# Pre-norm graph attention: bias tiles of odd index stored in head 0 instead of made and stored in head 1

## Chip, cores and metric

One core of a Trainium2 chip. The metric is the device time of one execution in microseconds (us), on the slowest core, which here is the only one. Lower is better.

## What is computed

`x` is 2048 x 256, `adj` is 2048 x 2048 (under 1% of its entries are not zero), the projections are 256 x 2048 and `Wout` is 2048 x 256. There are 8 heads of width 256.

```python
h = relu(layernorm(x))
q, k, v = [(h @ W).reshape(8, 2048, 256) for W in (Wq, Wk, Wv)]
a = einsum('hnd,hmd->hnm', q, k) / 16
a = a + adj + adj
mask = adj == 0
a = where(mask, 0, softmax(where(mask, -1e6, a)))
out = einsum('hnm,hmd->hnd', a, v).transpose(1, 0, 2).reshape(2048, 2048) @ Wout
return x + out
```

The bias, 2 x adj with a very low value where adj is zero, is the same for all heads.

## The kernel before, in words

**Staging.** All products are made with float16 pairs: a value is a high part plus a low part (ScalarE makes the high one, VectorE or GpSimd subtracts for the low one), and TensorE adds high x high, high x low and low x high. A head h works on 256 rows of h, since the reshape cuts rows into heads. Its stages: q and k (L413 to L415), v and v folded with the head's slice of Wout into `vw` (L413 to L427), and then 16 tiles of 128 rows.

**One tile t.** TensorE makes the scores, 128 x 2048, in the four banks of `work` (L483 to L485). VectorE adds `bias[u]` (u is t modulo 2) in two halves into `a[u]` and takes the row maximum (L978), and writes a shift (L986). ScalarE takes the exponential in place (L615), and copies it to the float16 `p_hi` (L626). `p_lo[u]` is `a - p_hi`: by GpSimd in head 0 (`lo_part`, L338), by VectorE in all others (L995). SP's queue then turns `p_hi` (L212) and `p_lo` (L217) by DMA transposes into `pT[u]`. TensorE multiplies by `vw` (`apply`, L494 and L497) into `yps[u]`, and VectorE adds that, divided by the row's sum, to `y` (L1011, L1014). `p_hi` is one buffer. TensorE's order is scores of t + 2, then `apply` of t.

**Order by hand.** Every engine's order is written out, with counting semaphores between them. `two_tiles(kind, h, i)` on ScalarE and VectorE is the body of the loops over pairs of tiles. Before the change `kind` is "first" (head 0), "second" (head 1), "third" (heads 2 to 6) or "last" (head 7).

**The bias before the change.** A bias tile takes a load of 1 MB of `adj` into `raw[u]` (L606, from ScalarE's queue), a mask by VectorE (L915 in head 0, L920 in head 1), a scaling from `raw[u]` into `bias[u]` (L595 on ScalarE; L323 on GpSimd for the first three tiles), and the combination of both in `bias[u]` by VectorE (L930). Head 0 does this for all 16 tiles, since it needs them. GpSimd stores the eight even tiles (u = 0) to `bias_dram` in head 0 (`store_bias`, L329); tile 2c + 2's store stands in GpSimd's order between `lo_part` of tile 2c and that of tile 2c + 1. The odd tiles (u = 1) are not stored in head 0. Head 1 loads the even tiles back (`load_bias`, L629), makes the odd ones once more with eight further loads, masks, scalings and combinations, and stores these. Heads 2 to 7 load all 16 tiles. In head 0 ScalarE waits ahead of a scaling into `bias[0]` until the last store from `bias[0]` has landed (L591); `bias[1]` has no such wait in head 0, and one in head 1 (L593).

**GpSimd's other work.** `row_scales(g)` (L281 to L300) makes the layer norm's factors for the next head's rows and waits for VectorE's row statistics (L818). In head 0 it stands behind `two_tiles(0)`. `load_x` (L306) and `load_wo` (L313) load the next head's inputs. At the end of a head ScalarE squares Wout's slice (`wo_square`, L563) and TensorE sums the squares (L398) before it goes on.

Of the kernel before, what the change touches and what calls it, by code (L numbers as in the profile page):

```python
# [6 lines left out]
def preln_graph_attention(nc, x, adj, wq, wk, wv, wout, out):  # L7
# [8 lines left out]
    H = wq.shape[1] // D  # L16
# [35 lines left out]
    with ctx:  # L52
# [215 lines left out]
        def _(pool):  # L268
# [71 lines left out]
            def two_tiles(c):  # L340

                lo_part(c, 0)
                store_bias(c + 1, 0, 2 * c + 3)
                lo_part(c, 1)

# [4 lines left out]
            store_bias(0, 0, 1)  # L350
            scale_adj(2)
# [10 lines left out]
            store_bias(0, 1, T + 1)  # L362
            load_x(2)
            row_scales(2)
            with pool.Fori(1, 6) as c:
                store_bias(c, 1, T + c + 1)
            load_wo(2)
            for c in range(6, T // 2):
                store_bias(c, 1, T + c + 1)

            with pool.Fori(3, H) as g:
                load_x(g)
                row_scales(g)
                load_wo(g)
# [169 lines left out]
        def _(act):  # L544
# [36 lines left out]
            def bias_tile(h, c, u):  # L581

                t = 2 * c + u
                if h == 0:
                    loads, made = c, t
                    act.wait_ge(raw_loaded[u], 16 * c + 16)
                else:
                    act.wait_ge(raw_loaded[u], 16 * (T // 2 + c) + 16)
                if not (isinstance(c, int) and c == 0 and h == 0):
                    if u == 0:  # L590
                        act.wait_ge(bias_stored[0], 16 * c)  # L591
                    elif h == 1 and not (isinstance(c, int) and c == 0):
                        act.wait_ge(bias_stored[1], 16 * c)  # L593
                    act.wait_ge(bias_used, T * h + t - 1)
# [4 lines left out]
            def load_raw(h, c, u, gone):  # L599
# [59 lines left out]
            def bias_before(kind, s, i, u):  # L659

                if kind == "first" and not (isinstance(s, int) and s == T - 1):
                    bias_tile(0, i + u + 1, 1 - u)
                if kind == "second" and u == 0:
                    bias_tile(1, i + 1, 1)

            def bias_after(kind, i, u):

                end = isinstance(i, int) and i == T // 2 - 2
                if kind == "first":
                    if end and u == 0:  # L670
                        act.wait_ge(bias_stored[0], 16 * (T // 2))
                        load_bias(0, 0)
                elif kind == "second":
                    if u == 0:
                        load_bias(0 if end else i + 2, 0)
                    elif end:
                        act.wait_ge(bias_stored[1], 16 * (T // 2))
                        load_bias(0, 1)
# [3 lines left out]
            def raw_after(kind, i, u):  # L682
                if kind == "first":

                    c, v, tile = i + u + 2, 1 - u, 2 * i + u + 5
                    if not isinstance(i, int) or tile < T:
                        load_raw(0, c, v, tile - 1)
                    elif tile == T + 1:
                        load_raw(1, 0, 1, T)
                elif kind == "second" and u == 1:  # L690
                    if not isinstance(i, int) or i < T // 2 - 2:
                        load_raw(1, i + 2, 1, T + i + 2)
# [10 lines left out]
            def start_head(kind, h):  # L703
                if kind == "second":
                    units_qk_pair(h, 0)
                    bias_tile(1, 0, 1)
                    with act.Fori(1, CP) as cp:
                        units_qk_pair(h, cp)
                    load_raw(1, 1, 1, T + 1)
                else:  # L710
                    units_qk(h)
# [8 lines left out]
                if kind != "second":  # L720
                    load_bias(1, 1)
# [61 lines left out]
            load_raw(0, 2, 0, 3)  # L783
            head("first", 0)
            start_head("second", 1)
            head("second", 1)
            start_head("third", 2)
            with act.Fori(2, H - 1) as h:
# [364 lines left out]
```

## Time and profile before

| | us |
|---|---|
| median of three runs | 1821.16 |
| lowest, highest of them | 1811.89, 1822.8 |
| profiled execution | 1817.23 |
| its span | 1815.7 |
| TensorE busy in it | 1702.8 (94%) |
| VectorE, ScalarE, GpSimd busy | 1154.4, 818.1, 140.8 |

How to read it: PE is TensorE, PEld its weight loads, DVE VectorE, ACT ScalarE, POOL GpSimd, SP SyncE; a q behind a name means the engine's sequencer or queue. A line of the windows view has a stretch from the span's start, its length, each engine's busy time with its count of instructions (PE, PEld, DVE, ACT, POOL), then the TensorE clock granted as a share of full speed, the mean busy share of the 16 DMA engines, and what they moved in GB/s. That share can read above 1 where packets of several queues overlap. A line of the timeline has start, duration, engine, line, operation, tiles, and in brackets how long the engine idled ahead of it and what ended that. In a line of waits, the engine named first waited for the second; total, times and longest. "DMA to landing" is the time from a transfer's issue until its semaphore is complete.

### The profile page before, as it was taken

The page shows a single profiled execution, that of the slowest core. Times are in us where ns is not written, and L with a number is a line of the kernel's source. Part 1 is how long each engine was busy: PE and PEld are TensorE (multiplying, and loading weights), DVE is VectorE, ACT ScalarE, POOL GpSimd, SP SyncE. Part 2 cuts the span into 40 slices and gives each one's busy share as a digit, 9 for nine tenths or more (in the row PEclk, how much of TensorE's full clock was granted, in tenths as well). Part 3 has the DMA queues.
Part 4 walks back from the last instruction along what each step waited for, and adds up shares of the span by engine and source line. Part 5 has one row for each costly group of instructions (what it writes and reads, how often), then busy time and mean ns, then how long its engine had stood idle before and what let it go on. Part 6 is the DMA issues. An engine that isn't in the chain of part 4 may idle for free.

```text
span 1815.7 us, 30311 instructions
## 1 busy us (share of the span) xinstructions
PE 1702.8 (94%) x10264; PEld 1013.7 (56%) x10264; DVE 1154.4 (64%) x2033; ACT 818.1 (45%) x858; POOL 140.8 (8%) x154
## 2 busy tenths in 40 slices
PE   5766999999999999999999999999999999999997
PEld 4533456645566555755567455664557655575554
DVE  5865886678756666466665566546665666646664
ACT  7344774546634444334344343343433534434432
POOL 1334442000000000000000000000000000000000
PEclk9887999999999999999999999999999999999999
DMA  6166985399935788158861778428882488816885
GB/s 243 70 133 185 234 225 131 90 220 255 263 83 131 204 211 210 41 139 209 210 159 41 184 202 221 109 75 197 215 210 66 123 192 218 209 44 148 224 215 118
DMA packets 568433, 302.28 MB, mean 166 GB/s; under 512 B 542912, under 2 KB 545472, under 8 KB 549952
## 3 DMA queue, kind: packets, MB, share of 16 engines
q1 hardware_dynamic: 546336, 149.19, 41.4%
q10 hardware_dynamic: 17856, 130.03, 20.8%
q0 software_dynamic: 4192, 22.55, 3.7%
q14 instruction: 36, 0.29, 0.1%
q8 instruction: 13, 0.21, 0.0%
HBM read 146.80 MB, written 18.87 MB: 91 GB/s over the span
## 4 chain that ended last, share of the span: by engine, by line
PE 74%; DMA 9%; issue 6%; DVE 5%; ACT 3%; POOL 2%; DVEq 0%; ACTq 0%; POOLq 0%; SPq 0%
PE yps L494 19%; PE yps L497 9%; PE work L483 9%; PE work L485 9%; PE work L484 9%; DMA pT<-p_sp 8%; PE work L413 4%; PE work L414 4%; PE work L415 4%; PE work L425 2%; PE work L426 2%; PE work L427 2%; DVE p_sp L995 1%; ACT p_sp L626 1%; ACT a L615 1%
## 5 line engine op out<-in xcount | busy, mean ns | idle before, releaser
L494 PE MATMUL yps<-vw,pT 128*128 128x512 f16 x2048 | 681.4, 384 | 54.2 <-DMA pT<-p_sp 54.2
L497 PE MATMUL yps<-vw,pT 128*128 128x256 f16 x2016 | 555.2, 275 | 0.0
L615 ACT ACTIVATE a<-a,shift,kappa 128x2048 f32<-128x2048 f32 x128 | 268.1, 2094 | 578.9 <-DVE shift L986 578.9
L978 DVE CUSTOM_DVE_ANT_0 a<-work,bias 128x1024 f32<-128x1024 f32 x256 | 311.3, 1224 | 291.2 <-PE work L485 253.6
L483 PE MATMUL work<-kT,qT 128*128 128x512 f16 x1024 | 388.9, 380 | 6.6 <-DVE half_max L978 6.6
L484 PE MATMUL work<-kT,qT 128*128 128x512 f16 x1024 | 388.7, 380 | 0.0
L485 PE MATMUL work<-kT,qT 128*128 128x512 f16 x1024 | 388.6, 379 | 0.0
L494 PEld LDWEIGHTS yps<-vw,pT 128*128 128x128 f16 x2048 | 202.3, 99 | 307.2 <-issue 69.5
L626 ACT ACTIVATE p_sp<-a 128x2048 f16<-128x2048 f32 x128 | 244.6, 1911 | 79.4 <-DMA pT<-p_sp 49.1
L995 DVE TENSOR_TENSOR p_sp<-a,p_sp 128x2048 f16<-128x2048 f32 x112 | 256.1, 2286 | 4.2 <-ACT p_sp L626 1.2
L497 PEld LDWEIGHTS yps<-vw,pT 128*128 128x128 f16 x2016 | 199.3, 99 | 34.1
L483 PEld LDWEIGHTS work<-kT,qT 128*128 (+1 forms) x1024 | 100.3, 98 | 130.3 <-issue 11.3
L485 PEld LDWEIGHTS work<-kT,qT 128*128 (+1 forms) x1024 | 100.4, 98 | 121.3 <-issue 0.8
L484 PEld LDWEIGHTS work<-kT,qT 128*128 (+1 forms) x1024 | 100.3, 98 | 107.3 <-issue 0.6
L1011 DVE SCALAR_TENSOR_TENSOR y<-yps,rdenom,y 128x256 f32 (+1 forms) x128 | 61.9, 484 | 140.4 <-PE yps L497 132.4
L595 ACT ACTIVATE bias<-raw,s_bias 128x2048 f32<-128x2048 f32 x21 | 84.8, 4040 | 33.4 <-DMA raw<-in_adj_dram 22.6
L611 ACT ACTIVATE vT<-work 128x512 f16<-128x512 f32 x64 | 37.3, 595 | 98.8 <-PE work L415 98.7
L611 ACT ACTIVATE qT<-work 128x512 f32 (+1 forms) x64 | 38.0, 597 | 90.3 <-PE work L415 90.2
L425 PE MATMUL work<-wo,vT 128*128 128x256 f16 x256 | 70.9, 277 | 8.1 <-DVE wo L866 8.1
L413 PE MATMUL work<-xT,wq_hi 128*128 128x256 f16 x256 | 73.5, 287 | 4.6 <-issue 3.9
L415 PE MATMUL work<-xT,wq_lo 128*128 128x256 f16 x256 | 73.5, 287 | 0.0
L414 PE MATMUL work<-xT,wq_hi 128*128 128x256 f16 x256 | 73.5, 287 | 0.0
(114 smaller groups left out, 1784.3 us busy)
## 6 DMA issues: line engine op xcount, KB each, us to landing
bias<-bias_dram ACTq DMA_DIRECT2D x104, 1024.0 KB, 5.0
raw<-in_adj_dram ACTq DMA_DIRECT2D x20, 1024.0 KB, 5.4
bias_dram<-bias POOLq DMA_DIRECT2D x16, 1024.0 KB, 5.3
raw<-in_adj_dram SPq DMA_DIRECT2D x4, 1024.0 KB, 8.4
pT<-p_sp SPq DMA_TRANSPOSE x256, 4.7
vw<-in_L_gnn_Wq_dram SPq DMA_DIRECT2D x4, 512.0 KB, 6.7
a<-in_L_gnn_Wk_dram SPq DMA_DIRECT2D x4, 512.0 KB, 9.9
pT<-in_L_gnn_Wv_dram SPq DMA_DIRECT2D x4, 512.0 KB, 13.3
```

Source lines behind the costliest of these rows:

```text
L413: pe.matmul(o, hi, xT[:, 0, :, k, :], start=(k == 0), stop=False)
L414: pe.matmul(o, hi, xT[:, 1, :, k, :], start=False, stop=False)
L415: last = pe.matmul(o, lo, xT[:, 0, :, k, :], start=False, stop=(k == KC - 1))
L483: pe.matmul(work[:, b, :], hi, kT[:, 0, k, cols], start=(k == 0), stop=False)
L484: pe.matmul(work[:, b, :], hi, kT[:, 1, k, cols], start=False, stop=False)
L485: last = pe.matmul(work[:, b, :], lo, kT[:, 0, k, cols], start=False, stop=(k == KC - 1))
L494: pe.matmul(yps[:, u, :], pT[:, u, 0, m, :], vw[:, m, :, :].rearrange("p s d -> p (s d)"), start=(m == 0), stop=False)
L497: last = pe.matmul(yps[:, u, D:2 * D], pT[:, u, 1, m, :], vw[:, m, 0, :], start=False, stop=(m == T - 1))
L615: act.activation(a[:, u, :], a[:, u, :], ACT.Exp, bias=shift[:, u:u + 1], scale=kappa[:, 0:1], accum_out=row_sum[:, u:u + 1])
L626: act.activation(p_hi, a[:, u, :], ACT.Copy).then_inc(p_hi_ready, 1)
L978: dve.tensor_tensor_reduce(a[:, u, cols], work[:, 2 * half:2 * half + 2, :].rearrange("p b n -> p (b n)"), bias[:, u, cols], 1.0, MASKED, ...
L995: dve.tensor_tensor(p_lo[u], a[:, u, :], p_hi, ALU.subtract).then_inc(p_split, 1)
```

## The change

All 16 bias tiles are stored to `bias_dram` in head 0, and head 1 loads all of them, as the heads behind it do. "second" is gone: heads 1 to 6 are one kind, "next". GpSimd issues the odd tiles' stores behind `lo_part` of the odd tiles; ScalarE waits ahead of a scaling into `bias[1]` for the last store from it, and at the end of head 0 for the last odd store before it loads bias tile 1.

```diff
@@ gpsimd
             def two_tiles(c):
-
                 lo_part(c, 0)
                 store_bias(c + 1, 0, 2 * c + 3)
                 lo_part(c, 1)
+                store_bias(c + 1, 1, 2 * c + 4)
...
             store_bias(0, 0, 1)
+            store_bias(0, 1, 2)
             scale_adj(2)
...
-            store_bias(0, 1, T + 1)
-            load_x(2)
-            row_scales(2)
-            with pool.Fori(1, 6) as c:
-                store_bias(c, 1, T + c + 1)
-            load_wo(2)
-            for c in range(6, T // 2):
-                store_bias(c, 1, T + c + 1)
-
-            with pool.Fori(3, H) as g:
+            with pool.Fori(2, H) as g:
@@ scalar
-            def bias_tile(h, c, u):
-
+            def bias_tile(c, u):
                 t = 2 * c + u
...
+                act.wait_ge(raw_loaded[u], 16 * c + 16)
+                if not (isinstance(c, int) and c == 0):
+
+                    act.wait_ge(bias_stored[u], 16 * c)
+                    act.wait_ge(bias_used, t - 1)
...
             def bias_before(kind, s, i, u):
 
                 if kind == "first" and not (isinstance(s, int) and s == T - 1):
-                    bias_tile(0, i + u + 1, 1 - u)
-                if kind == "second" and u == 0:
-                    bias_tile(1, i + 1, 1)
+                    bias_tile(i + u + 1, 1 - u)
 
             def bias_after(kind, i, u):
 
                 end = isinstance(i, int) and i == T // 2 - 2
                 if kind == "first":
-                    if end and u == 0:
-                        act.wait_ge(bias_stored[0], 16 * (T // 2))
-                        load_bias(0, 0)
-                elif kind == "second":
-                    if u == 0:
-                        load_bias(0 if end else i + 2, 0)
-                    elif end:
-                        act.wait_ge(bias_stored[1], 16 * (T // 2))
-                        load_bias(0, 1)
+                    if end:
+                        act.wait_ge(bias_stored[u], 16 * (T // 2))
+                        load_bias(0, u)
...
             def start_head(kind, h):
-                if kind == "second":
-                    units_qk_pair(h, 0)
-                    bias_tile(1, 0, 1)
-                    with act.Fori(1, CP) as cp:
-                        units_qk_pair(h, cp)
-                    load_raw(1, 1, 1, T + 1)
-                else:
-                    units_qk(h)
+                units_qk(h)
...
-                if kind != "second":
-                    load_bias(1, 1)
+                load_bias(1, 1)
@@ vector
-                elif kind == "second":
-                    if u == 0:
-                        dve.wait_ge(bias_loaded[0], 16 * i + 16)
-                    else:
-                        dve.wait_ge(bias_made, T + i + 1)
-                    if isinstance(t, int):
+                else:
+                    dve.wait_ge(bias_loaded[u], 16 * (T // 2) * (h - 1) + 16 * i + 16)
+                    if isinstance(h, int) and h == 1 and isinstance(t, int):
                         dve.wait_ge(p_split, T + t - 1)
-                else:
-                    dve.wait_ge(bias_loaded[u], 16 * (T // 2) * (h - 1 - u) + 16 * i + 16)
...
             def start_head(kind, h):
-                if kind == "second":
-                    mask_tile(1, 0, 1)
-                    bias_tile(1, 0, 1)
                 units_qk(h)
...
-                    adj = kind == "first" and not (isinstance(t, int) and t == T - 3) or kind == "second" and u == 0
+                    adj = kind == "first" and not (isinstance(t, int) and t == T - 3)
...
-            start_head("second", 1)
-            head("second", 1)
-            start_head("third", 2)
-            with dve.Fori(2, H - 1) as h:
-                head("third", h)
-                start_head("third", h + 1)
+            start_head("next", 1)
+            with dve.Fori(1, H - 1) as h:
+                head("next", h)
+                start_head("next", h + 1)
             head("last", H - 1)
```

ScalarE's `load_raw` and its end (`head`, `start_head`) are cut in the same way.

## Rows read from the trace of the kernel before

**Rows 1.** Part 1 of the page, the whole span.

```profile
PE 1702.8 (94%) x10264; PEld 1013.7 (56%) x10264; DVE 1154.4 (64%) x2033; ACT 818.1 (45%) x858; POOL 140.8 (8%) x154
```

**Rows 2.** Windows of heads 1, 2 and 4, and the sum over heads 1 to 6.

```profile
285.46:506.07 220.61, 212.91 (x1282) 126.19 (x1282) 158.04 (x255) 120.15 (x109) 12.46 (x21) 0.98 0.75 191
506.07:718.93 212.86, 210.44 (x1282) 126.07 (x1282) 131.53 (x239) 88.65 (x101) 4.05 (x12) 0.99 0.66 162
...
934.65:1152.18 217.53, 211.62 (x1282) 126.13 (x1282) 131.16 (x239) 88.65 (x102) 4.02 (x12) 0.98 0.63 158
...
sum 1297.74, PE 1266.13 PEld 756.51 DVE 814.20 ACT 563.39 POOL 32.57; mean PE 211.02 PEld 126.09 DVE 135.70 ACT 93.90 POOL 5.43
```

**Rows 3.** Windows, loops over tiles of heads 0, 1 and 2.

```profile
190.00:274.00 84.00, 78.69 (x419) 41.23 (x417) 73.69 (x126) 63.53 (x41) 36.81 (x13) 0.98 0.95 238
385.00:490.00 105.00, 103.83 (x556) 54.03 (x555) 79.17 (x128) 62.85 (x46) 3.42 (x6) 1.00 0.99 251
600.00:705.00 105.00, 105.00 (x570) 55.48 (x568) 68.61 (x126) 44.15 (x42) 0.82 (x1) 1.00 0.83 205
```

**Rows 4.** TensorE's waits, 60 to 290 us: total, times, longest.

```profile
PE yps L494 <- DMA pT<-p_sp: 34.5, 4, 17.3
PE sums L398 <- ACT wo L563: 1.8, 1, 1.8
```

**Rows 5.** Timeline of TensorE in head 0: start, us, what.

```profile
199.04 0.38 PE L494 MATMUL yps<-vw,pT 128*128 128x512 f16 x1
...
204.24 0.38 PE L483 MATMUL work<-kT,qT 128*128 128x512 f16 x1
...
213.52 0.38 PE L494 MATMUL yps<-vw,pT 128*128 128x512 f16 x1 [3.94 <-DMA pT<-p_sp]
...
220.40 0.38 PE L483 MATMUL work<-kT,qT 128*128 128x512 f16 x1
```

**Rows 6.** Groups of instructions by tile bias and by line L329.

```profile
L930 DVE SCALAR_TENSOR_TENSOR bias<-mask,bias x24: 2283/2293/3111, 71.8 to 494.4; 128x2048 f32<-128x2048 uint8 x24
...
L329 POOL DMA_DIRECT2D bias_dram<-bias x16: 531/576/772, 74.4 to 497.0; - x16
...
DMA to landing us min/median/max: 4.2/5.3/11.3
```

**Rows 7.** Timelines of GpSimd and ScalarE in head 1.

```profile
379.24 0.64 POOL L329 DMA_DIRECT2D bias_dram<-bias  x1 [0.92 <-POOL rstd L294]
...
384.76 4.02 ACT L595 ACTIVATE bias<-raw,s_bias 128x2048 f32<-128x2048 f32 x1 [10.79 <-DMA bias_dram<-bias]
```

**Rows 8.** Timelines of four engines in head 0, around tile 6.

```profile
186.29 1.91 ACT L626 ACTIVATE p_sp<-a 128x2048 f16<-128x2048 f32 x1
...
186.87 2.29 DVE L930 SCALAR_TENSOR_TENSOR bias<-mask,bias 128x2048 f32<-128x2048 uint8 x1
...
188.36 4.75 POOL L338 TENSOR_TENSOR p_sp<-a,p_sp 128x2048 f16<-128x2048 f32 x1 [8.02 <-ACT p_sp L626]
...
193.20 1.76 SPq L217 DMA_TRANSPOSE pT<-p_sp  x1
...
200.17 4.09 POOL L338 TENSOR_TENSOR p_sp<-a,p_sp 128x2048 f16<-128x2048 f32 x1
```

**Rows 9.** Line L217, p_lo's transposes, 169 to 274 us.

```profile
DMA to landing us min/median/max: 4.3/4.4/9.1
```

**Rows 10.** Windows, three stretches of head 0's loop.

```profile
169.00:190.00 21.00, 21.00 (x116) 11.08 (x114) 20.19 (x31) 14.30 (x10) 6.30 (x3) 1.00 0.64 186
199.00:209.00 10.00, 10.00 (x56) 5.29 (x55) 9.13 (x16) 8.62 (x6) 5.51 (x3) 1.00 1.06 292
209.00:219.00 10.00, 6.06 (x27) 2.96 (x26) 9.36 (x18) 8.59 (x6) 3.89 (x1) 0.83 1.09 234
```

**Rows 11.** Timelines of GpSimd and VectorE, start of head 0.

```profile
88.12 7.32 POOL L323 TENSOR_SCALAR bias<-raw,s_bias 128x2048 f32<-128x2048 f32 x1 [12.92 <-DVE row_max L983]
...
108.59 2.29 DVE L930 SCALAR_TENSOR_TENSOR bias<-mask,bias 128x2048 f32<-128x2048 uint8 x1
```

More of the change, by code:

```diff
@@ L579, in w_high @@
                                ).then_inc(w_hi_ready[n], 1)
-            def bias_tile(h, c, u):
+            def bias_tile(c, u):
                 t = 2 * c + u
-                if h == 0:
-                    loads, made = c, t
-                    act.wait_ge(raw_loaded[u], 16 * c + 16)
-                else:
-                    act.wait_ge(raw_loaded[u], 16 * (T // 2 + c) + 16)
-                if not (isinstance(c, int) and c == 0 and h == 0):
-                    if u == 0:
[L591 to L594, printed above, removed]
+                act.wait_ge(raw_loaded[u], 16 * c + 16)
+                if not (isinstance(c, int) and c == 0):
+                    act.wait_ge(bias_stored[u], 16 * c)
+                    act.wait_ge(bias_used, t - 1)
                 act.activation(bias[:, u, :].rearrange("p (c r) -> p c r", c=H),
@@ L597, in bias_tile, with load_raw @@
                                scale=s_bias[:, 0:1]).then_inc(adj_scaled, 1)
-            def load_raw(h, c, u, gone):
+            def load_raw(c, u, gone):
                 act.wait_ge(mask_made, gone)
@@ L686, in raw_after @@
                     if not isinstance(i, int) or tile < T:
[L687 to L692, printed above, removed]
+                        load_raw(c, v, tile - 1)
             def two_tiles(kind, h, i):
@@ L782, in _ @@
             split_p(0, 1, 0, 1)
-            load_raw(0, 2, 0, 3)
+            load_raw(2, 0, 3)
             head("first", 0)
-            start_head("second", 1)
-            head("second", 1)
-            start_head("third", 2)
-            with act.Fori(2, H - 1) as h:
-                head("third", h)
-                start_head("third", h + 1)
+            start_head("next", 1)
+            with act.Fori(1, H - 1) as h:
+                head("next", h)
+                start_head("next", h + 1)
             head("last", H - 1)
@@ L965, in softmax_shift @@
                         dve.wait_ge(p_split, t - 1)
-                elif kind == "second":
-                    if u == 0:
-                        dve.wait_ge(bias_loaded[0], 16 * i + 16)
-                    else:
-                        dve.wait_ge(bias_made, T + i + 1)
-                    if isinstance(t, int):
+                else:
+                    dve.wait_ge(bias_loaded[u], 16 * (T // 2) * (h - 1) + 16 * i + 16)
+                    if isinstance(h, int) and h == 1 and isinstance(t, int):
                         dve.wait_ge(p_split, T + t - 1)
-                else:
-                    dve.wait_ge(bias_loaded[u], 16 * (T // 2) * (h - 1 - u) + 16 * i + 16)
                 for half in range(2):
@@ L1036, in two_tiles @@
                     t = 2 * i + u
-                    adj = kind == "first" and not (isinstance(t, int) and t == T - 3) or kind == "second" and u == 0
+                    adj = kind == "first" and not (isinstance(t, int) and t == T - 3)
                     softmax_shift(kind, h, t + 2, i + 1, u)
                     if adj:
-                        mask_tile(0 if kind == "first" else 1, i + u + 1, 1 - u)
+                        mask_tile(0, i + u + 1, 1 - u)
                     split_p(kind, h, t + 1, i + u, 1 - u)
                     if adj:
-                        bias_tile(0 if kind == "first" else 1, i + u + 1, 1 - u)
+                        bias_tile(0, i + u + 1, 1 - u)
                     update_y(h, t, u)
@@ L1120, in _ @@
             head("first", 0)
-            start_head("second", 1)
-            head("second", 1)
-            start_head("third", 2)
-            with dve.Fori(2, H - 1) as h:
-                head("third", h)
-                start_head("third", h + 1)
+            start_head("next", 1)
+            with dve.Fori(1, H - 1) as h:
+                head("next", h)
+                start_head("next", h + 1)
             head("last", H - 1)
```

## Prediction

> **What bounds the kernel now.** I read the totals first: TensorE is busy for 1702.8 of 1815.7 us, no other engine for more than 64% [rows 1]. So the change can pay or cost only where TensorE idles. Next come windows, cut at the points where ScalarE squares the next head's slice of Wout, once a head. Head 1 takes 220.61 us; the six heads 1 to 6 sum to 1297.74, so heads 2 to 6 have a mean of 215.43, from 212.86 to 217.53 [rows 2]. TensorE's instructions are the same in all (x1282), so the excess of 5.2 us is what the second half of the bias costs where it stands now. Then the DMA share in the loops over the tiles: 0.83 in head 2, 0.99 in head 1, 0.95 in head 0 [rows 3]. In head 2's loop TensorE is never idle (105.00 of 105 us), in head 1's a little (103.83), in head 0's more (78.69 of 84), and what ends its idle time in head 0 is nearly always a transpose of p landing in pT: 34.5 us in 4 waits [rows 4]. So head 0, to which the change moves work, is the tightest stage: its queues nearly full, VectorE busy for 73.69 of 84 us [rows 3].
>
> **What goes from head 1.** It holds for each of eight odd tiles a raw load, a mask and a combination on VectorE, a scaling on ScalarE and a store by GpSimd. The combination is 2293 ns [rows 6]; the mask, of the same 2048 columns, I put at the same. After, head 1 only loads tiles, as heads 2 to 7 do. The 8 x 2 x 2.29 = 36.7 us on VectorE and 8 x 4.02 = 32.2 us on ScalarE [rows 7] lie beside TensorE and pay nothing by themselves, and 8 MB of DMA leave. One place where it was on the path is seen: the first of these stores behind GpSimd's row scales is issued at 379.24, and ScalarE waits 10.79 us for it to land before it scales the next tile [rows 7]. What is late next is what limits heads 2 to 6, so I take head 1 to their mean: 220.61 - 215.43 = 5.2 us gained. Its bounds are the fastest and the slowest of these heads: 7.8 us and 3.1 us.
>
> **What comes into head 0.** All 16 masks, scalings and combinations are already made there. New are eight stores of 1 MB on GpSimd's queue, two kinds of wait, and one load at the end.
> - *GpSimd's issue.* A store takes 0.58 us to issue [rows 6] and now stands ahead of the subtraction that makes the next even tile's p_lo. For tile 6 ScalarE's p_hi is done at 186.29 + 1.91 = 188.20 and the subtraction starts at 188.36; tile 7's bias is combined at 186.87 + 2.29 = 189.16 [rows 8]. GpSimd will wait for that, issue, and start at about 189.85: 1.5 us later. The subtraction takes 4.75 us here, and 4.09 at 200.17, where it starts behind the combination [rows 8]; so its end moves by 1.5 - 0.66 = 0.8 us. Tiles 4 to 14, six of them, repeat this. The Trainium skill, "SBUF — State Buffer", section "SBUF: two separate sides", has VectorE and GpSimd take a shared pair of ports exclusively for a whole instruction. The trace agrees: 188.36 to 189.16 is about what 4.75 has over 4.09. Without that rule one would charge 1.5 us, 9.0 in all if nothing covered it.
> - *Its cover.* Tile 6's p_lo goes to its transpose at 193.20 [rows 8], the median landing is 4.4 us [rows 9], and TensorE starts that tile's product with vw at 199.04 [rows 5]: 1.4 us of cover for 0.8, if the transpose is not slowed, which the next item does. I charge 1.0 us for all tiles (bounds 0 and 6 x 1.5 = 9.0).
> - *DMA load.* From head 2's loop to head 1's, over the same 105 us, five more megabytes add 0.16 to the share [rows 3]: 0.16 x 105 / 5 = 3.4 us of the sixteen engines for a megabyte. Head 0's 190 to 274 hold 0.95 x 84 = 79.8 us, and get four stores more (tiles 7, 9, 11 and 13): 93.4. The 10 us that moved most in this loop, 292 GB/s, show a share of 1.06 [rows 10]; the share reads 1.09 right behind with only 234 GB/s, so I hold 1.06 for what can be had. 93.4 / 1.06 = 88.1: +4.1 us. A stall brings clock with it: behind the one of 3.94 us TensorE's product, 5.20 us before (199.04 to 204.24), takes 6.88 (213.52 to 220.40), in a stretch of granted clock 0.83 [rows 5, 10]. One such stall more, at two chances in three, is 1.1 us. Together 5.2. Bounds: 0 (the gaps take them; 169 to 190 has a share of 0.64 [rows 10]) and 13.6 + 4 x 1.7 = 20.4 (each store wholly serial, a stall behind each).
> - *Ramp.* Tile 1's store falls into the 12.92 us in which GpSimd waits until 88.12 [rows 11]: 0. Tile 3's comes when its combination ends, 108.59 + 2.29 = 110.9 [rows 11], while TensorE is in the first of the four long waits for pT. What TensorE does from there to the longest wait, 17.3 us [rows 4], hangs on it. I charge 1.0 (bounds 0 and 3.4). Tile 5's comes with the end of that longest wait: 0.5 (0 to 3.4).
> - *Waits on bias_stored[1].* ScalarE scales tile 2i+3 only when tile 2i+1 is stored. The even buffer has this wait in the same loop already; stores land in 4.2 to 11.3 us [rows 6], two tiles' time apart. I take 0. The other end is 10.79 once, as in head 1 where the store was held back on GpSimd's queue [rows 7]; in head 0 tile 3's store stands ahead of the row scales.
> - *End of head 0.* ScalarE now waits until tile 15's store has landed, ahead of its last split and of the squaring for which TensorE waits 1.8 us already [rows 4]. Tile 15's store follows the last combination. By tile 7's pattern that is issued at 189.8, and the next p_hi starts a tile's time (two times 5.20 us [rows 5]) after 186.29 [rows 8], at 196.7: 6.9 us later. With the median landing, 5.3 us, it is free; with the longest, 11.3 [rows 6], it costs 4.4. I take 0.5.
>
> Sum: head 0 +1.0 + 5.2 + 1.0 + 0.5 + 0.5 = +8.2; head 1 -5.2; net **+3.0 us**. The profiled execution took 1817.23 us (span 1815.7), 3.9 below the median of the three runs, 1821.16; the mean of all four is 1818.3. From the profiled one the sum is 1820.2, from the mean 1821.3. Forecast: **1821 us**, which is no change (about 1%, 18 us, is what a measurement of this kernel can tell from none).
>
> **Rivals.**
> *A: the stores are hidden, head 1's gain stays.* For it: a share of 0.64 in 169 to 190 [rows 10], and a store that nobody reads before head 1. Against it: shares of 1.06 and 1.09 and a stall of TensorE where the loop is full. Time: 1818.3 - 5.2 = 1813.1, with head 1 at its best 1810.5. The Trainium skill, "DMA: Bandwidth & Descriptors", section "Where 436 GB/s comes from", gives 435 GB/s for the fabric and about 358 for one core's memory traffic. A tile of head 0 would now move three times 1.05 MB in 10.4 us, 302 GB/s, which by that page fits, and A would win. The trace leans the other way: with transposes in the mix the best 10 us moved 292 GB/s.
> *B, slower: late transposes stall TensorE at every tile.* The median p_lo transpose lands in 4.4 us, the worst of the loop in 9.1 [rows 9], and that one, issued behind a store, is TensorE's stall of 3.94 us [rows 5]. Before, only odd tiles have a store ahead; now every tile has. If the 11 tiles 5 to 15 lose 2.5 us each more (between nothing and 3.94 + 1.7), that is 27.5, so 1818.3 + 27.5 - 5.2 = 1840.6. It decides the sign once new stalls in head 0 sum to over 5.2 us, and passes 1% at 23. Against: no store of the loop has such a follower each time; the median is near the least, 4.3.
> *C: the change gives less than it says:* head 1 does not come down to the others, since its late first store may not be what held it, and heads with the same work differ by 4.7 us [rows 2]. Then 1818.3 + 8.2 = 1826.5.
>
> **How the numbers follow.** Forecast 0.50 (1814 to 1828), A 0.22, B 0.12, C 0.16. Only B, and not all of it, passes +18 us: slower 0.08. Faster by over 18 us would take more than three times head 1's excess; 0.04 is left for what I do not see. Same 0.88. The range goes from A's best less a little run spread (1808) to near half-way into B (1834).
>
> **What would show it.** Head 1 between squarings at 213 to 217 us: right; at 220, C. The squaring that ends head 0 is at 285.46 now; near 293 is the forecast, 285 to 287 is A, beyond 305 B. The share of head 0's loop at 1.0 or more, and more than two waits of TensorE for pT after 160 us. Even tiles' subtraction at 4.09 us, right behind a store; none of ScalarE's waits on a store before the end. It would be wrong if head 0's end moved without new waits for pT, or if heads 2 to 7 changed.

## The result, and the profile after

The median went from 1817.06 to 1807.25 us (20 executions each, 1809.15 to 1825.57 and 1791.54 to 1827.6): a ratio of 0.993, 95% interval 0.9906 to 0.9954. The interval leaves out 1, so the kernel is faster, by less than the 1% that I took for what can be told from no change; the median is 0.75 us below the range. Ratios and their intervals, here and below, leave out executions more than 1.5% above the fastest of the same kernel, four of the changed kernel's, from 1824.51 us up; the median of its other sixteen is 1803.38 us. The spread more than doubled, from 16 to 36 us, and is 23 us among the sixteen. The profiled execution took 1814.76 us (span 1813.2).

Both the size and the places were missed. Part 1 of the page after:

```profile
PE 1693.1 (93%) x10264; PEld 1009.6 (56%) x10264; DVE 1128.1 (62%) x2017; ACT 786.2 (43%) x850; POOL 137.8 (8%) x154
```

Windows of heads 1, 2 and 4 after, cut at the same squarings as [rows 2], and the sum over heads 1 to 6:

```profile
311.06:522.35 211.29, 208.71 (x1282) 125.22 (x1282) 132.73 (x239) 88.65 (x101) 8.12 (x13) 1.00 0.65 160
522.35:733.78 211.43, 208.75 (x1282) 125.30 (x1282) 131.39 (x239) 88.65 (x101) 4.01 (x12) 1.00 0.67 163
...
945.68:1157.43 211.75, 208.75 (x1282) 125.27 (x1282) 131.39 (x239) 88.64 (x101) 4.01 (x12) 1.00 0.66 162
...
sum 1269.19, PE 1252.46 PEld 751.50 DVE 789.69 ACT 531.90 POOL 28.14; mean PE 208.74 PEld 125.25 DVE 131.62 ACT 88.65 POOL 4.69
```

The first number of the first row says that head 0 ends at 311.06 us, 25.6 later than the 285.46 of [rows 2]. Heads 1 to 6 sum to 1269.19 in place of 1297.74: 28.55 less, of which head 1 gave 9.32 and heads 2 to 6, whose work the diff doesn't touch, 19.2. All six are now alike, 211.2 to 211.9. Two large movements of opposite sign, then, and a small difference. By the medians head 0 took less than in this execution: 28.55 - 9.8 = 18.7 us, or 28.55 - 13.7 = 14.9 by the sixteen.

Head 0's loop after, against [rows 3], and two stretches at its end:

```profile
190.00:274.00 84.00, 75.30 (x386) 38.33 (x384) 68.49 (x122) 54.62 (x35) 33.99 (x16) 0.96 1.12 253
253.00:274.00 21.00, 19.05 (x102) 9.76 (x100) 18.70 (x35) 10.62 (x8) 6.75 (x5) 1.00 1.16 215
274.00:295.00 21.00, 3.08 (x10) 1.46 (x11) 5.24 (x8) 8.05 (x5) 4.63 (x2) 0.56 1.25 147
```

The DMA share rises from 0.95 to 1.12, but in the last stretch, at the highest share, the least is moved: 147 GB/s, while TensorE is busy for 3.08 of 21 us. TensorE's waits from 60 to 315 us, against [rows 4]:

```profile
PE yps L486 <- DMA pT<-p_sp: 55.8, 6, 19.9
...
PE sums L390 <- ACT wo L555: 1.8, 1, 1.8
```

21.3 us more in waits for pT, nearly all in one. In the stretch of that stall TensorE's granted clock is 0.56 (third line of the windows above). Timelines of TensorE, SyncE's queue, GpSimd and ScalarE around it:

```profile
291.92 0.58 PE L486 MATMUL yps<-vw,pT 128*128 128x512 f16 x1 [19.87 <-DMA pT<-p_sp]
...
257.99 5.89 SPq L212 DMA_TRANSPOSE pT<-p_sp  x1
265.05 15.85 SPq L217 DMA_TRANSPOSE pT<-p_sp  x1
...
259.36 0.58 POOL L329 DMA_DIRECT2D bias_dram<-bias  x1 [5.59 <-DVE bias L892]
...
269.38 0.56 POOL L329 DMA_DIRECT2D bias_dram<-bias  x1 [4.42 <-DVE bias L892]
...
282.19 1.91 ACT L611 ACTIVATE p_sp<-a 128x2048 f16<-128x2048 f32 x1 [16.07 <-issue]
```

Each of two transposes has a store issued within 5 us behind it. So have most others of this loop, which land sooner; the landings of p_lo's transposes (L217), 169 to 300 us, against [rows 9]:

```profile
DMA to landing us min/median/max: 4.4/7.2/26.7
```

The first (p_hi, L212, at 257.99) lands after 24.1 us, the second (p_lo, L217, at 265.05) after 26.7, where before the longest of p_lo was 9.1 [rows 9] and of p_hi, 190 to 274 us, 6.9. All of them are slower, from a median of 4.4 us to 7.2 for p_lo, and a few by far. ScalarE's next p_hi is held until 282.19, just as the first has landed; TensorE's product until 291.92, as the second has.

And VectorE, in what heads 3 to 6 of before lost. Its waits of one kind from 500 to 1600 us, before and then after:

```profile
DVE a L978 <- issue: 27.6, 4, 7.4
```

```profile
DVE a L935 <- issue: 3.7, 1, 3.7
```

Four idle stretches of some 7 us, in which VectorE waited for nothing that the profile shows, are gone; one of 3.7 us is left, and others hide under waits for TensorE. They stood where its loop over heads jumps back (line L1124). The chain of before, over the first of them:

```profile
786.26 0.05 DVE shift L986
786.31 0.03 issue
786.34 0.06 DVEq L1124
786.40 3.34 issue
789.74 0.04 DVEq L1124
...
790.02 0.05 DVEq L976
790.07 3.13 issue
793.19 0.02 DVEq L976
...
793.30 0.12 DVE a L978
```

Two stretches in which nothing runs (holes, from here on), 3.34 and 3.13 us, with a handful of instructions between. The part of the DMA view on queues has, in 786 to 793 us of before:

```profile
q14 instruction: 2, 0.02, 1.5%
```

Two packets of code, one for each hole. TensorE pays ten microseconds later: it waits 2.96 us for pT, until 803.60. In head 4 such a wait also costs clock; windows of before, from its start to its jump's wait and the 30 us from there:

```profile
934.65:1010.00 75.35, 74.09 (x557) 54.51 (x558) 38.70 (x67) 28.27 (x44) 0.73 (x1) 1.00 0.31 74
1010.00:1040.00 30.00, 26.52 (x127) 13.12 (x126) 19.05 (x39) 12.85 (x12) 2.50 (x10) 0.89 0.79 192
```

Over the whole head TensorE is busy for 211.62 us before [rows 2], for 208.75 after: 2.9 of the 5.8 us that the head lost are slower work, the rest is the wait.

### The profile page after: what moved, and what is told of

It is laid out like the page before. It is cut to its first block, busy times and chain, and to the rows that moved or that the text cites. A ratio compares the mean times of both kernels' runs of the same rounds, so it can differ in the third digit from the quotient of the medians.

```text
span 1813.2 us, 30309 instructions
## 1 busy us (share of the span) xinstructions
PE 1693.1 (93%) x10264; PEld 1009.6 (56%) x10264; DVE 1128.1 (62%) x2017; ACT 786.2 (43%) x850; POOL 137.8 (8%) x154
## 4 chain that ended last, share of the span: by engine, by line
PE 80%; DMA 6%; DVE 5%; issue 5%; ACT 2%; POOL 2%; DVEq 0%; SPq 0%; ACTq 0%; POOLq 0%
PE yps L486 21%; PE work L475 10%; PE work L477 10%; PE work L476 10%; PE yps L489 10%; DMA pT<-p_sp 6%; PE work L405 4%; PE work L406 4%; PE work L407 4%; PE work L417 2%; PE work L419 2%; PE work L418 2%; DVE a L935 1%; POOL p_sp L338 1%; DVE p_sp L952 1%
## 5 line engine op out<-in xcount | busy, mean ns | idle before, releaser
L405 PE MATMUL work<-xT,wq_hi 128*128 128x256 f16 x256 | 70.5, 275 | 4.6 <-issue 3.9
L405 PE MATMUL work<-xT,wk_hi 128*128 128x256 f16 x256 | 70.9, 277 | 2.1 <-DVE kT L852 2.1
L405 PE MATMUL work<-xT,wv_hi 128*128 128x256 f16 x256 | 70.1, 274 | 1.7 <-DVE kT L852 1.7
L406 PE MATMUL work<-xT,wk_hi 128*128 128x256 f16 x256 | 71.0, 277 | 0.0
```

The source lines that it names most:

```text
L405: pe.matmul(o, hi, xT[:, 0, :, k, :], start=(k == 0), stop=False)
L406: pe.matmul(o, hi, xT[:, 1, :, k, :], start=False, stop=False)
```

## The experiments

In the expectations, P is that the place of VectorE's loop in its program sets the cost of the jump back, S that the stores cost head 0 its time, F that a fixed order of stores and transposes on one queue prevents the worst of it. Ratios are to the kernel before.

### Head 0: what the odd stores do

**no_odd_stores.** The changed kernel without its eight odd stores; heads 1 to 7 load their odd bias tiles from the even tiles' places, so they compute with other values.

```diff
-                store_bias(c + 1, 1, 2 * c + 4)
...
-            store_bias(0, 1, 2)
```

> The changed kernel without the eight odd stores; the odd bias tiles of heads 1 to 7 are loaded from the even tiles' place, so their values are others, and the traffic of those heads is the same. Theory S (stores are head 0's cost): head 0 ends near 285 us on the trace, as before the change, instead of 311, with TensorE's waits for pT after 160 us at about 5 us, and the time is about 20 us under the changed kernel's median of 1807, so 1785 to 1790. Rival W (the late stall of 19.9 us came from ScalarE's or GpSimd's new order, or from a disturbance of that one execution): head 0 stays over 295 us and the time over 1797.

Median 1788.62 us, ratio 0.9829 (0.9801 to 0.9858). Head 0 ends at 286.03, its loop has two stalls for pT, 4.38 and 0.99 us, and a share of 0.94. So the stores are what head 0 pays for, and not the load of tile 1, which is still there. This run has no waits on bias_stored[1] either, so it does not part the two. The price is 0.993 - 0.9829 = 0.0101 of 1817 us, 18.4 us. I take it by ratios, as runs of different sessions differ by themselves (the median of the kernel before is 1813.94 to 1819.79 us in them); by medians without the slowest executions it is 1803.38 - 1788.62 = 14.8.

**odd_eighth.** The odd stores cut to an eighth of their columns, the odd tiles' loads again from the even places (other values in heads 1 to 7).

```diff
+                pool.dma_start(bias_dram[ds(c, 1), 1, :, 0:N // 8]...,
+                               bias[:, 1, 0:N // 8]).then_inc(bias_stored[1], 16)
```

> The changed kernel, with the odd tiles' stores cut to an eighth of their columns (0.13 MB in place of 1 MB; same queue, same waits, same count) and the odd bias loads of heads 1 on taken from the even tiles' place, so that later heads read other values. Theory V (the bytes: the stores and the transposes share the DMA engines' time): head 0 ends near the run without odd stores, 286 to 289 us, ratio 0.983 to 0.986. Rival N (the presence of a store on GpSimd's queue beside a transpose is what breaks the transpose down, whatever its size): transposes land in 15 to 25 us in the second half of head 0, a stall of 10 us or more stays, head 0 ends at 300 us or later.

1794.65 us, ratio 0.9869 (0.9829 to 0.9908); head 0 ends at 289.56, the longest stall of its loop is 3.9 us, the longest transpose 11.7. The waits and GpSimd's issues are those of the changed kernel, so they are not what costs most. Of the 18.4 us, the bytes are by the ratios about 11 (0.0061 of 1817); the other 7, for eight small stores with their waits and issues, are uncertain, since the two intervals overlap. V holds for the larger part, though head 0's end and the ratio lie just past its ranges; N's long stalls don't come.

**odd_on_sp.** All bytes as in the changed kernel, but the odd stores are issued by SyncE, between the two transposes of a tile.

```diff
+                    if isinstance(h, int) and h == 0 and u == 0:
+                        store_odd(j)
                     turn_lo(sp.snap(T * h + 2 * j + u + 1), u)
```

> The changed kernel with the odd tiles' stores issued from SyncE's queue, between the transpose of an even tile's high part and that of its low part, instead of from GpSimd's. The same bytes move. If what slows the transposes is that stores and transposes of different queues are served in turns, then one queue in order helps: landings of transposes in head 0 stay under 12 us, no stall of 10 us or more, head 0 ends near 290 to 298 us, time 1790 to 1800. If it is the bytes alone (four megabytes a pair of tiles, too many for the queues), head 0 ends at 295 to 311 as now and the time stays at 1800 to 1815.

1801.8 us, ratio 0.992 (0.9882 to 0.9959). Head 0 ends at 290.84; its loop moves 260 GB/s at a share of 1.05, with stalls of 4.35 and 5.27 us, and the longest transpose takes 15.8, past the 12 expected. No stall near 20 us is in this profile. But the interval covers the changed kernel's 0.993: in time the two can't be told apart, and against no_odd_stores, of the same session, these stores cost 1801.8 - 1788.62 = 13.2 us.

**odd_on_act.** The same stores issued by ScalarE, on the queue of its loads.

```diff
+                    if kind == "first" and u == 0:
+                        store_odd(i + 1)
```

> The changed kernel with the odd tiles' stores issued from ScalarE's queue, behind the next load of raw. On SyncE's queue head 0 ended at 290.8 us in the profile, on GpSimd's at 311 and 307.6. Theory Q (what breaks the transposes down is a store on GpSimd's queue, whose transfers stand in turns with theirs): any other queue helps, head 0 ends at 288 to 296, time 1795 to 1803. Theory F (what helped on SyncE's queue was that store and transposes of one queue stand in a fixed order): on ScalarE's queue the store still runs beside the transposes, head 0 ends at 300 or later and the time is 1803 to 1812.

1834.76 us, ratio 1.0115 (1.0088 to 1.0141), slower than both. Head 0 ends at 326.50. TensorE's waits from 60 to 330 us sum to 71.1, the longest 23.9; one transpose takes 29.0:

```profile
PE yps L484 <- DMA pT<-p_sp: 71.1, 4, 23.9
```

Some 32 us of the sum lie ahead of 190 us, where the kernel before has 29.2; the rest is two stalls, of 15.26 and 23.86 us. Head 0 ends 41 us later than before, and the interval is clear of the changed kernel's: this queue is the worst of the three for the stores, by far more than F's 1803 to 1812 us. ScalarE's own order explains little of it: from 160 us on it waits 3.5 us in all for the combinations that it would store, and its loads of adj still land in 6.4 us in the median (6.1 in the changed kernel). Why stores on this queue slow a transpose so much more is not shown.

**all_on_sp.** All 16 stores on SyncE's queue, each between the two transposes of a tile.

```diff
+                    if isinstance(h, int) and h == 0 and not (u == 1 and isinstance(j, int) and j == T // 2 - 1):
+                        store(j + u, 1 - u)
                     turn_lo(sp.snap(T * h + 2 * j + u + 1), u)
```

> The changed kernel with all sixteen stores on SyncE's queue, each between the transpose of the high part of tile t and that of its low part, for tile t + 1. GpSimd no longer waits for a combination nor issues ahead of its subtraction, which in the kernel before started 2 us behind p_hi for odd tiles. Theory F with Q: landings of all transposes in head 0 stay at or under 9 us, GpSimd's subtraction starts within 0.3 us of p_hi on all tiles, head 0 ends at 286 to 291 us and the time is 1790 to 1800. If the bytes alone matter it ends as with the odd stores there, 290.8, time 1802.

1795.53 us, ratio 0.9892 (0.9859 to 0.9924): head 0 ends at 288.18. That is 0.0038 under the changed kernel's ratio, 6.9 us, but the two intervals meet, so that it is the better way to make the change is likely and not shown. Nor is it F's doing. Behind 160 us TensorE still waits 14.5 us for pT, in three stalls up to 8.57 (5.3 us before), and the longest transpose takes 20.4, where F had 9. What is saved lies in the ramp, where GpSimd no longer issues stores (that this is the reason is not tested). TensorE's waits from 60 to 190 us, 29.2 us in the kernel before and in the changed one:

```profile
PE yps L492 <- DMA pT<-p_sp: 19.3, 4, 14.1
```

**The changed kernel's head 0 from execution to execution.** Four profiles have all sixteen stores on GpSimd's queue as in the changed kernel: its own, and dve_peel, after_pad12 and after_pad76 of the next section, which differ from it in VectorE's code alone. The executions took 1814.76, 1813.52, 1800.0 and 1795.7 us, and head 0 ends at 311.06, 307.55, 294.08 and 290.17. What is left of the time without head 0's part is 1503.7 to 1506.0 us in all four: what varies is head 0. In the two long ones TensorE has one stall of 19.87 and of 19.36 us; in the short ones the longest behind 190 us are 5.59 and, in after_pad76, 4.28:

```profile
271.76 0.38 PE L487 MATMUL yps<-vw,pT 128*128 128x512 f16 x1 [4.28 <-DMA pT<-p_sp]
```

So with the same stores on the same queue head 0 can end as early as in odd_on_sp, and the profile of 311.06 is a late one. The sixteen's median, 1803.38 us, puts the end near 298 to 300 (an estimate: 1803.38 less 1503.7 to 1506.0). What calls up the long stall in one execution and not in another stays open. In both profiles that have it, the load of the next Wout slice and the transpose of the next x stand within 11 us of the late transposes; no run takes these away.

### Heads 2 to 6: why did untouched heads get faster?

**dve_peel.** The changed kernel with head 1 written out on VectorE ahead of the loop, as before; the loop starts at instruction 799 of VectorE's program (495 in the changed kernel, 827 in the one before).

```diff
-            with dve.Fori(1, H - 1) as h:
+            head("next", 1)
+            start_head("next", 2)
+            with dve.Fori(2, H - 1) as h:
```

> The changed kernel with one edit: VectorE's head 1 is written out ahead of its loop over heads, as it was before, so that the loop starts at head 2 and its code lies 304 instructions later. Nothing of what is computed or waited for differs. Theory P (place of code): the 6.6 to 7.4 us that VectorE idled ahead of tile 2 in heads 3 to 6 before the change come from the jump back to the start of its loop over heads, and depend on where the loop's code lies; they were 3.2 us or less after. If so, here they are back at 6.6 to 7.4 us in heads 3 to 6, those heads take 215 to 217 us each instead of 211.7, and the whole is 14 to 20 us slower than the changed kernel (near 1823). Rival D (DMA traffic at the head's start, which the change altered): heads stay at 211 to 212 us and the time stays near 1807.

1800.53 us, ratio 0.9902 (0.9869 to 0.9936). Heads 2 to 6 stay at 211.2 to 212.1, without the idle stretch: P's forecast failed. So it isn't a matter of how many heads the loop holds, nor of a loop that simply stands later in the program.

**before_pad128, before_pad32, before_pad64.** The kernel before, with nothing but that many increments of an unused semaphore on VectorE in head 0, to move all that follows.

```diff
+                        for _ in range(pads[0]):
+                            dve.sem_inc(padded, 1)
```

> The kernel before with 128 semaphore increments added to VectorE's program in head 0, ahead of the first update of y, where VectorE idles 11 us; they move the code of its loop over heads by 128 instructions. Theory P: the idle time ahead of tile 2 in heads 3 to 6 changes from 6.6 to 7.4 us to another value, the same in all four heads; if the new place is a good one (3 us or less) these heads fall from 216.1 to about 212 us and the whole is 16 us faster than before, near 1801; if it is an equally bad one, the time is unchanged. Rival D: idle time and time unchanged, 1817, beyond at most 1 us for the added increments.

1818.34 us, ratio 0.9989 (0.9961 to 1.0017); loop from 955. The four idle stretches stay (7.29, 6.75, 6.85, 6.35), heads 3 to 6 take 216.26, 217.05, 215.87 and 215.11.

> The kernel before with 32 such increments, which move the start of VectorE's loop over heads from 827 to 859, 37 instructions ahead of the next multiple of 64 and of 128. Nothing of the bias is changed. Theory P2: the second stretch goes, VectorE idles 3 to 4 us ahead of tile 2 in heads 3 to 6, these take about 212 us instead of 216.1, and the time is 14 to 18 us under before, near 1802, with head 0 at 285 and head 1 at 220 us as before. Rival V: the body and its waits are those of before, so the idle time stays at 6.6 to 7.4 us and the time at 1817.

1799.62 us, ratio 0.9928 (0.9896 to 0.996); loop from 859. Heads 2 to 6 take 212.73, 211.71, 211.73, 211.48 and 211.68; head 1, still with its odd tiles, 219.91. VectorE's waits from 500 to 1600 us:

```profile
DVE a L980 <- issue: 3.6, 1, 3.6
```

And over the same jump as above, 779 to 787 us, one packet of code ahead of VectorE's restart in place of two (from 500 to 1600 us both kernels fetch 24; the other now comes behind the restart):

```profile
q14 instruction: 1, 0.01, 1.0%
```

> The kernel before with 64 semaphore increments at the same place, loop over heads from instruction 891. Theory P with a period of 128: 891 lies half a period off 827, so the stretch is gone, heads 3 to 6 take 211.6 us and the time is 1800 to 1805 us, as with 32 increments. Rival R (a period of 64): 891 is as bad as 827, heads 3 to 6 stay at 215 to 217 us and the time within 4 us of the kernel before.

1800.66 us, ratio 0.9905 (0.9867 to 0.9943); loop from 891. Heads 3 to 6 take 211.0 to 213.6.

These three settle the main point: with the bias scheme of before in every line, 32 instructions that compute nothing give as much as the whole change does. 128 give nothing. The 4 us a head that heads 3 to 6 lost before were a matter of where code lies, and can be had without the change. That in the changed kernel they went by its moved code too, and not by anything else in it, is the nearest reading; the runs that follow were made to test it.

**after_pad12, after_pad76, start_571_body_379, after_start_827, start_827_body_379.** Could the changed kernel be made to lose it again? Increments put its loop at 507, 571 and 827; in two of them six more inside the loop give it the 379 instructions that it had before, in place of 373.

> The changed kernel with 12 semaphore increments added to VectorE's program in head 0, where VectorE idles 11 us; they move the start of its loop over heads from instruction 495 of its program to 507. In the kernel before it starts at 827, and the chain of waits at each jump back shows two stretches in which nothing runs: 3.3 us at the jump, and 3.1 us more at instruction 832 or 833, five behind the start; moving it by 128 left both. The changed kernel shows only the first. Theory P2 (the code comes in blocks whose borders lie at multiples of 64 or 128 instructions, and a border right behind the loop's start costs a second fetch): 507 is as far ahead of 512 as 827 is ahead of 832, so VectorE's idle time ahead of tile 2 returns to 6.6 to 7.4 us in heads 2 to 6, these take 215 to 217 us instead of 211.7, and the time rises by 15 to 21 us, to about 1825. Rival V (the 6 instructions that the loop's body lost, or the simpler sum in its wait, are what helped): no change, 1807.

1814.12 us, ratio 0.9972 (0.9928 to 1.0015); heads 2 to 6 at 211.1 to 212.8, idle once for 3.72. P2's forecast failed.

> The changed kernel with 76 semaphore increments ahead of the second half of tile 0 in head 0 on VectorE, so that its loop over heads begins at instruction 571 of VectorE's program, as far behind a multiple of 64 (59), and of 128 (59), as the 827 of the kernel before; 495, 507, 799 and 859 were free of the second idle stretch, 827 and 955 had it. Theory P (the place of the loop's first instruction in the program, with a period of 128): the idle of 6.6 to 7.4 us comes back in heads 3 to 6, heads 2 to 6 or 3 to 6 take 215 to 217 us each in place of 211.6, and the time is some 15 to 19 us above the changed kernel's, 1819 to 1828 us. Rival Q (what freed heads 2 to 6 lies in the changed head 1 or in the size of the loop's body, 373 against 379): heads 2 to 6 stay at 211 to 212, idle at most 3.7, and the time within 4 us of the changed kernel's.

1802.41 us, ratio 0.9928 (0.9891 to 0.9965); heads 2 to 6 at 210.9 to 213.0. Not the long stretch, nor even the short one: shift ends at 778.66 and the next tile's combination starts at 779.95, behind a wait of 1.29 us for TensorE. The queue of code from 500 to 1600 us, first before's, then this one's:

```profile
q14 instruction: 24, 0.20, 0.1%
```

```profile
q14 instruction: 2, 0.02, 0.0%
```

At this place next to nothing of the loop is fetched anew. For TensorE it is worth nothing more: the heads take what they take with one idle stretch of 3.7 us. P's forecast, that the long stretch would come back, failed again.

> The changed kernel with the loop over heads at VectorE instruction 571, as in the last such run, and six more semaphore increments spread over its body, one beside each wait of the odd tiles for their bias, so that the body is 379 instructions long, as in the kernel before: both ends then lie as far behind a multiple of 128 as the 827 and 1205 of before. Theory P (where the loop's two ends, and the small loops in it, lie in the program decides what a jump back costs): the idle of 6.6 to 7.4 us comes back ahead of tile 2 in heads 2 to 6, each takes 215 to 217 us, and the time is 15 to 20 us above the run at 571 without the six, 1817 to 1823 us. Rival Q (something else in the changed kernel than place and length has freed heads 2 to 6): they stay at 211 to 212 us and the time at 1800 to 1808 us.

1811.9 us, ratio 0.9958 (0.9929 to 0.9986); two packets of code again from 500 to 1600 us, at most 0.2 us of such idle time at a jump, heads 2 to 6 at 211.0 to 211.4 (213.1 once). P's forecast failed. The time lies between the two forecasts; head 0 ends late in this profile, at 323.85.

> The changed kernel with 332 semaphore increments on VectorE in head 0, so that its loop over heads begins at instruction 827, where the kernel before has it; body of 373 instructions. Theory P (the place of the loop in the program): the idle of 6.6 to 7.4 us ahead of tile 2 comes back in heads 2 to 6, each takes 215 to 217 us, the time is 15 to 20 us over the changed kernel's 1807, so 1820 to 1830 us. Rival Q (the shorter body or something else in the changed loop): heads 2 to 6 stay at 211 to 212 us, time within 6 us of the changed kernel's.

1826.85 us, ratio 1.0005 (0.9968 to 1.0042); heads 2 to 6 at 210.9 to 213.3, so P failed here too. The time says nothing about the loop: the 332 increments leave VectorE idle in head 0 for 31.8 us, and head 0 ends at 336.74.

> As the run before it, with six increments more in the body: the loop runs from 827 to 1205, exactly as in the kernel before. Theory P: long idle stretch in heads 2 to 6, whatever the run before it showed. Rival Q: none, heads 2 to 6 at 211 to 212 us.

One execution, 1815.25 us; heads 2 to 6 at 211.0 to 213.0, code packets as at 571:

```profile
DVE a L939 <- issue: 0.8, 5, 0.2
```

So the instruction number by my count of the compiled program isn't the whole rule: by it, this loop lies exactly where before's did, and is held where that one was fetched anew. That place decides is shown, in before between one hole and two, in the changed kernel between one and none. Which places are good stays open. So does what took the second hole away in the changed kernel: at none of the five starts tried there did it come back, with 373 or 379 instructions, so that something else in its code plays a part is not ruled out.

**all_on_sp_pad76.** The two gains in one kernel.

> All sixteen stores on SyncE's queue among the transposes, and the loop over heads at VectorE instruction 571, where the jump back showed no idle time. If the two gains are separate: head 0 ends at 286 to 291 us, heads 1 to 6 take 211.0 to 211.5 us, and the time is 1790 to 1797 us, ratio 0.986 to 0.990, faster than both kernels. If the place of the loop moves head 0's timing too, head 0 may end up to 5 us away from 288.2 us either way.

1799.68 us, ratio 0.9891 (0.9861 to 0.9921), above the 1790 to 1797 expected. Heads 1 to 5 are 211.2 to 211.4 as hoped (head 6 213.4), but head 0 ends at 296.49: a stall of 14.10 us stands where all_on_sp has 8.57, and VectorE is idle for 7.35 us behind the increments, where it waited 4.12 for TensorE without them. all_on_sp without the increments is as good; there was no second gain to add, as after_pad76 shows.

## Why the prediction was wrong, step by step

- *"Heads 2 to 6 have a mean of 215.43", and after as before.* This is the step that failed, and with it the term for heads 2 to 6, which I put at nothing. I took the mean as the limit of the work in these heads. It held 6.6 to 7.4 us of waiting for code in four of them, behind which TensorE waited 2.7 to 3.5 us and lost some clock. The row was there: head 2, entered without a jump back, took 212.86 where head 4 took 217.53, with the same instructions. I used that as scatter, for bounds and for rival C. Heads 2 to 6 gave 19.2 us, more than any term of the sum, and turned the sign (1.4 of it in head 2, where no such wait stood; that part is not explained). The prediction named a change in heads 2 to 7 only as what would make it wrong. That the wait for code was there, and goes by moved code alone, is shown (before_pad32, before_pad64); that moved code took it away in the changed kernel too is inferred.
- *Head 1, -5.2.* It measured -9.3. The mechanism was right, since the odd tiles' work went and head 1 is like the others; but the target I took it to was itself too slow by about 4, and the bound of 7.8 too narrow. In before_pad32, where the other heads are already at 211.9, head 1 has 219.91, an excess of 8.0.
- *DMA load, +5.2.* Mis-sized. All of head 0 measured +15 to +19 by the medians and +25.6 in the profile, for 8.2 forecast. The loop's share went to 1.12 and not to a ceiling of 1.06, and the bytes moved fell where it was highest; dividing load by a ceiling assumes that a full queue still moves what it did. What cost the time was latency: two transposes of 24.1 and 26.7 us, one stall of 19.87 where I charged 4.1 for load and two thirds of a 1.7 us loss of clock. The upper bound of 20.4 holds the medians' values and not the profile's. no_odd_stores shows that the stores are the cause, odd_eighth that the larger part goes with their bytes.
- *GpSimd's issue, ramp.* The pattern was as drawn: a subtraction stands right behind its store (issued at 249.08, then 249.67) and takes 4.10 us. The ramp's two waits for pT, 60 to 190 us, are what they were, in the profile before and then after, so nothing is seen of the 1.5 charged there:

```profile
PE yps L494 <- DMA pT<-p_sp: 29.2, 2, 17.3
```

```profile
PE yps L486 <- DMA pT<-p_sp: 29.2, 2, 17.4
```

- *Waits on bias_stored[1], 0.* From 190 us to the end of head 0 none of ScalarE's waits after is put down to a store; the 16.07 us at 282.19 end with a transpose's landing. It holds. *End of head 0, 0.5:* TensorE's wait for the squaring is 1.8 us as before, so nothing of the 0.5 is seen.
- *Rival A* kept head 1's gain, 5.2 to 7.8 us for a measured 9.3, and had head 0 wrong. By the Trainium skill, "DMA: Bandwidth & Descriptors", section "Where 436 GB/s comes from", 302 GB/s fit below its 358 and 435. The trace says otherwise: the first 21 us of head 0's loop after, 190 to 211, did move 300 GB/s, but the whole of it moved 253, and its end 147. The measurement decides.
- *Rival B* had the mechanism of head 0: late transposes behind stores, and its sign was only turned by heads 2 to 6, which no case held. It spread the loss over eleven tiles at 2.5 us; it comes in a few stalls instead, of which one is near 20 us in some executions and not in others.
- *Rival C* is refuted: head 1 came down by more than forecast.

That the time stayed within 1%, to which the prediction gave 0.88, is luck. Two errors cancelled in part: some +7 to +11 us in head 0 (15 to 19, less 8.2), and -23.4 in heads 1 to 6 (28.6 less 5.2).

## What to carry to other kernels

Where heads (or layers) with the same instructions differ by a few us in a profile, find out why before taking their mean as a floor: look for idle time put down to "issue" right behind a jump back, and for packets of code in the DMA view. When a change moves code, its effect through placement must be told apart from its own, and a few dozen empty instructions in the old kernel do that. And do not price added transfers in a full stage by their bytes alone: what counts is the transfer that somebody waits for. On whose queue the new ones stand can matter too: the same stores gave a ratio of 0.993 on GpSimd's queue, 0.992 on SyncE's, which is no difference, and 1.0115 on ScalarE's. And one profile is one execution: where executions spread, profile a fast and a late one before pricing a stage.

## What was unexpected of the hardware

- A jump back to code that is fetched anew costs VectorE some 3.6 us where no other wait hides it, and 6.4 to 7.4 where a second packet of code is needed a few instructions behind the target (3.34 and 3.13 us, two packets). At 571 and 827 in the changed kernel it costs nothing (2 packets in 1100 us in place of 24 to 26). The Trainium skill, "Runtime: NRT & Kernel Launch", section "Instruction fetch mechanics", says that a taken branch out of the window of code held forces a fetch before work goes on; the trace agrees, as far as each of the two idle stretches has a packet of code beside it. It gives blocks of 16 KiB: the packets on VectorE's queue, q14, are 8 KB (0.20 MB in 24).
- A DMA transpose of p_lo, 4.4 us in the median of [rows 9], takes 7.2 where 1 MB stores for every tile run beside it, and single ones 20 to 29 us (26.7 with the stores on GpSimd's queue, 29.0 with odd ones on ScalarE's, 20.4 with all on SyncE's). The DMA engines then show their highest share (1.25) while they move 147 GB/s.
- Semaphore increments are not free on VectorE in number: 76 left 7.35 us idle in head 0 (all_on_sp_pad76), 128 left 12.2 (before_pad128) and 332 left 31.8, about 0.1 us each.
